# An attention and feed-forward block on eight cores: unit 1's rotary turn, unit 0's order and the feed-forward products rearranged

**Profile.** One profiled execution on the slowest core, in us unless ns is written; L12 is line 12 of the kernel. 1 busy time (PEld: TensorE's weight loads), 2 busy tenths in 40 slices (PEclk: granted clock), 3 DMA queues, 4 the chain that ended last, 5 costly groups with the idle time before them and its releaser, 6 DMA issues. The chain is left out here.

```text
span 397.2 us, 5567 instructions; the slowest of 8 cores (389.4 to 397.2 us)
## 1 busy us (share of the span) xinstructions
PE 354.2 (89%) x1710; PEld 242.7 (61%) x1710; DVE 245.6 (62%) x522; ACT 167.9 (42%) x324; POOL 218.0 (55%) x203
## 2 busy tenths in 40 slices
PE   3987857997799999999999999997999798979994
PEld 1675547665476567666666666674666564656562
DVE  3976753479647875696569567858595157602743
ACT  2341324543325444543454435453442455237651
POOL 5141624376638389838873896588438822655120
PEclk9998988999969999999999999999899899889999
DMA  7848406900088008701950194039101930000003
GB/s 213 221 135 193 101 1 144 201 2 2 1 194 179 0 1 189 159 0 11 233 128 3 30 226 91 0 68 229 25 0 11 230 78 0 1 2 1 2 0 106
DMA packets 17164, 33.86 MB, mean 85 GB/s; under 512 B 2800, under 2 KB 9968, under 8 KB 17136
## 3 DMA queue, kind: packets, MB, share of 16 engines
q1 hardware_dynamic: 17136, 33.51, 36.9%
HBM read 7.22 MB, written 1.05 MB: 21 GB/s over the span
## 5 line engine op out<-in xcount | busy, mean ns | idle before, releaser
L707 ACT ACTIVATE p_sb<-st_ps 128x512 f32<-128x512 f32 (+1 forms) x192 | 89.0, 488 | 117.1 <-PE st_ps L555 115.5
L951 POOL TENSOR_TENSOR acc<-acc,p_sb 128x1024 f32<-128x1024 f32 (+3 forms) x58 | 94.4, 1628 | 10.0 <-POOL acc L951 1.9
L929 POOL TENSOR_SCALAR_AFFINE_SELECT p_sb<-p_sb 128x256 f32<-128x256 f32 x64 | 31.5, 492 | 92.8 <-ACT p_sb L707 92.7
L554 PE MATMUL st_ps<-q,k 128*128 128x512 f32 (+1 forms) x192 | 75.1, 395 | 7.9 <-issue 4.6
L534 PE MATMUL g_ps<-k,q 128*128 128x256 f32 (+1 forms) x192 | 68.5, 392 | 9.5 <-DMA k<-parts 5.4
L570 PE MATMUL y_ps<-p_sb,v 128*64 128x512 f32 (+3 forms) x384 | 70.7, 502 | 0.7 <-POOL p_sb L929 0.7
L555 PE MATMUL st_ps<-q,k 65*128 65x512 f32 (+1 forms) x192 | 67.8, 357 | 0.0
L858 DVE TENSOR_REDUCE row_max_far<-g_ps 128x1 f32<-128x512 f32 x64 | 41.0, 682 | 31.3 <-PE g_ps L534 31.3
L554 PEld LDWEIGHTS st_ps<-q,k 128*128 128x128 f32 x192 | 37.1, 193 | 34.0 <-issue 22.5
L534 PEld LDWEIGHTS g_ps<-k,q 128*128 128x128 f32 x192 | 36.0, 193 | 22.6 <-DMA k<-parts 6.8
L570 PEld LDWEIGHTS y_ps<-p_sb,v 128*64 128x64 f32 x384 | 25.7, 138 | 36.7 <-issue 33.5
(11 more groups left out here) (84 smaller groups left out, 510.2 us busy)
## 6 DMA issues: line engine op xcount, KB each, us to landing
q<-parts SPq DMA_DIRECT2D x44, 256.0 KB, 6.0
k<-parts SPq DMA_DIRECT2D x44, 256.0 KB, 6.4
w_raw<-wqk SPq DMA_DIRECT2D x8, 256.0 KB, 7.3
out_acc<-x SPq DMA_DIRECT2D x2, 512.0 KB, 5.9
wv_raw<-wv SPq DMA_DIRECT2D x4, 256.0 KB, 6.6
wo_sb<-wo SPq DMA_DIRECT2D x1, 1024.0 KB, 8.7
q<-parts SPq DMA_DIRECT2D x8, 128.0 KB, 2.8
k<-parts SPq DMA_DIRECT2D x8, 128.0 KB, 2.7
```

Source lines behind the costliest of these rows:

```text
L554: mm(st, k1[s][:, h, P * j:P * j + P], q1[s][:, h, q], start=True, stop=False)
L707: A(probs(e), st_ps[e.n % 2][:, c0:HALF], ACT.Exp, scale=SCALE).then_inc(exp_done, 1)
L929: nc.gpsimd.affine_select(out=block_, in_=block_, compare_op=ALU.is_ge, fill=0.0, base=0, pattern=[[0, 2], [1, P]], channel_multiplier=-1) ...
L951: tt(a, a, pair(e.u, e.n, 0, HALF - c0), ALU.add).then_inc(acc_done, 1)
```

**Old kernel.**

| | before |
|---|---|
| median of 3 runs | 398.7 us |
| profiled execution's own time | 398.93 us |
| its span (slowest core; others 389.4 to 397.2) | 397.2 us |
| granted TensorE clock of that core, mean | 0.96 |
| TensorE (PE) busy | 354.2 us, 89% |
| VectorE (DVE) busy | 245.6 us, 62% |
| Pool busy | 218.0 us, 55% |
| ScalarE (ACT) busy | 167.9 us, 42% |

**Task.**

```python
xn = layernorm(x)                                   # rows of 256
proj = xn @ W_in.T + b_in                           # 16 heads, q, k, v of 64 each
q, k = rope(q), rope(k)                             # y_lo = lo*cos + hi*sin; y_hi = hi*cos - lo*sin
att = softmax(mask(q @ k.T * 64**-0.5))             # causal, 1024 x 1024 per head
attn = (att @ v) @ W_out.T + b_out
x_prev = shift xn by one row
xr, xk = mu * xn + (1 - mu) * x_prev                # one mu for r, one for k
ffn = sigmoid(xr @ W_r.T) * (relu(xk @ W_k.T)**2 @ W_v.T)
out = x + attn + ffn
```

**Change tried.**

- Unit 1's projections are read out of PSUM by ScalarE with the bias added (`lift`, into two idle slots of `p_sb`), multiplied by sine and cosine on Pool, and added on Pool. VectorE no longer turns unit 1. Unit 1's second half uses `acc` as its scratch, as unit 0's does.
- In `beginning`, `proj` and the turn are separate events; unit 1's second half is projected between the maxima; the bias product `bo` and the addition `xb` come behind `mt`; `wv` of unit 2 and `hi` of unit 1 come ahead of `mt`; the third run of warming matmuls is 6 instead of 10.
- Unit 0 takes the order of the other units (projections at steps 0, 1, 7 and 8 and not 4, 5, 8 and 9; its value projections at 2 and 11 and not 0 and 1).
- The first quarter's feed-forward products leave unit 0, its mix stays in `beginning`. All twelve products are in units 6 (seven) and 7 (five), and unit 6's maxima have their own places.
- A mix is four events of one instruction and not one event of four.

```diff
-WARM_FIRST, WARM_NEXT = 14, 10
+WARM_FIRST, WARM_NEXT, WARM_LAST = 14, 10, 6
+def mixes(f, steps):
+    return tuple((s, "ffx", f, part) for part, s in enumerate(steps))
 FFN_IN_UNIT = {
-    0: ((2, "ffk", 0), (3, "ffr", 0), (7, "ffv", 0)),
-    NP - 3: ((0, "ffs", 1), (2, "ffx", 1)),
-    NP - 2: ((1, "ffk", 1), (3, "ffr", 1), (5, "ffv", 1), (7, "ffs", 2), (8, "ffx", 2)),
-    NP - 1: ((0, "ffk", 2), (3, "ffr", 2), (4, "ffv", 2), (5, "ffs", 3), (6, "ffx", 3), (8, "ffk", 3), (10, "ffr", 3), (11, "ffv", 3)),
+    NP - 2: ((0, "ffk", 0, 0), (1, "ffr", 0, 0), (2, "ffv", 0, 0), (3, "ffs", 1, 0)) + mixes(1, (4, 4, 5, 5)) +
+            ((6, "ffk", 1, 0), (7, "ffr", 1, 0), (8, "ffv", 1, 0), (8, "ffs", 2, 0)) + mixes(2, (9, 9, 10, 10)) + ((11, "ffk", 2, 0),),
+    NP - 1: ((0, "ffr", 2, 0), (2, "ffv", 2, 0), (3, "ffs", 3, 0)) + mixes(3, (4, 4, 5, 5)) + ((7, "ffk", 3, 0), (8, "ffr", 3, 0), (11, "ffv", 3, 0)),
 }
+MAX_COUNTS = {NP - 2: (0, 0, 0, 0, 4, 4, 4, 2, 2, 4, 4, 0)}
 MAX_COUNT = (0, 0, 0, 4, 2, 3, 4, 2, 2, 4, 3, 0)
...
-        first_half, second_half = ((0, 1), (7, 8)) if u else ((4, 5), (8, 9))
+        for half, (first, second) in enumerate(((0, 1), (7, 8))):
...
-    work[2 if u else 0] += v_jobs[:1]
+    work[2] += v_jobs[:1]
...
-    work[11 if u else 1] += v_jobs[1:]
+    work[11] += v_jobs[1:] + ...
...
-    ev += [("xt", dict(half=0, c=c)) for c in range(CK)] + [("ln", dict(half=1)), ("xs", dict(half=0))] + warm(WARM_NEXT)
-    ev += proj(0, 0) + [("xt", dict(half=1, c=c)) for c in range(CK)] + [("xs", dict(half=1)), half_("radd", 0, 0), ("wv", dict(u=0))]
-    ev += warm(WARM_NEXT) + proj(1, 0)[:1] + [half_("hi", 0, 0), half_("lo", 0, 0), ("operands", dict(u=0, half=0))]
-    ev += proj(1, 0)[1:] + weights_of(1)[1:] + [half_("radd", 1, 0), v(0)] + proj(0, 1)[:1]
-    ev += [half_("hi", 1, 0), half_("lo", 1, 0), ("operands", dict(u=0, half=1))] + weights_of(2)[:1] + [("wvload", dict(u=2))]
-    ev += proj(0, 1)[1:] + [half_("radd", 0, 1), v(1), ("spread", {})] + mx(0, 8) + [v(2), ("bo", {})] + mx(8, 12) + [("ffs", dict(f=0))]
-    ev += mx(12, 16) + [v(3), half_("hi", 0, 1)] + mx(16, len(CHUNKS)) + [("mt", dict(u=0)), ("xb", {}), half_("lo", 0, 1)]
-    ev += proj(1, 1) + [half_("radd", 1, 1), ("wv", dict(u=2))] + weights_of(2)[1:2] + [half_("hi", 1, 1), half_("lo", 1, 1), ("ffx", dict(f=0))] + weights_of(2)[2:]
+    lifted = lambda half: [part_(kind, half, 1, part) for part in range(2) for kind in ("proj", "lift", "turn")]
+    ev += each("xt", 0) + each("xlo", 0) + [("ln", dict(half=1)), ("xs", dict(half=0))] + warm(WARM_NEXT)
+    ev += [part_("proj", 0, 0, 0), part_("turn", 0, 0, 0), part_("proj", 0, 0, 1)] + each("xt", 1) + each("xlo", 1)
+    ev += [part_("turn", 0, 0, 1), half_("radd", 0, 0), ("wv", dict(u=0))] + warm(WARM_LAST)
+    ev += [part_("proj", 1, 0, 0), part_("turn", 1, 0, 0), half_("hi", 0, 0), half_("lo", 0, 0), ("operands", dict(u=0, half=0))]
+    ev += [part_("proj", 1, 0, 1), part_("turn", 1, 0, 1), ("xs", dict(half=1))] + weights_of(1)[1:] + [half_("radd", 1, 0), v(0)] + lifted(0)
+    ev += [half_("hi", 1, 0), half_("lo", 1, 0), ("operands", dict(u=0, half=1)), half_("radd", 0, 1)] + weights_of(2)[:1] + [("wvload", dict(u=2))]
+    ev += [v(1)] + mx(0, 4) + [("spread", {})] + mx(4, 8) + lifted(1) + [half_("radd", 1, 1)] + mx(8, 12) + [v(2), ("ffs", dict(f=0))]
+    ev += mx(12, 16) + [v(3), half_("hi", 0, 1)] + mx(16, 20) + [("wv", dict(u=2)), half_("hi", 1, 1)] + weights_of(2)[1:2] + mx(20, len(CHUNKS))
+    ev += [("mt", dict(u=0)), ("bo", {}), ("xb", {}), half_("lo", 0, 1), half_("lo", 1, 1)] + [("ffx", dict(f=0, part=part)) for part in range(4)] + weights_of(2)[2:]
...
+            def do_lift(e):                                   # ScalarE
+                act.wait_ge(g_ready, e.job.after("g_ready"))
+                act.wait_ge(turns_in_0, 16 * N_PROJECTIONS[0])
+                A(lifted_of(e), g_ps[e.job.bank][:, :], ACT.Identity, bias=bqk_sb[:, e.u, e.part:e.part + 1]).then_inc(lifted, 1)
...
+            def do_turn(e):                                   # Pool
+                if e.u == 1:
+                    pool.wait_ge(lifted, e.before("lifted"))
+                    pool.wait_ge((turns_in_0, turns_in_1)[e.half], 16 * N_PROJECTIONS[e.half])
+                    pool.wait_ge(lo_ready, e.before("lo_ready"))
+                    turned = rope_of(e)
+                    cos, sin = (t[:, HALF * e.half:HALF * e.half + HALF] for t in (cos_sb, sin_sb))
+                    for into, turn in ((1, sin), (2, cos)) if e.part == 0 else ((0, cos), (3, sin)):
+                        tt(turned[:, into, :], lifted_of(e), turn, ALU.mult).then_inc(spun, 1)
...
-                if e.u >= 2:
+                if e.u >= 1:
                     tt(turned[:, 0, :], turned[:, 0, :], turned[:, 1, :], ALU.add)
```

More of the change, by code:

```diff
@@ L89, in at_least @@
     return max(count, 0)
+def mixes(f, steps):
+    return tuple((s, "ffx", f, part) for part, s in enumerate(steps))
 FFN_IN_UNIT = {
-    0: ((2, "ffk", 0), (3, "ffr", 0), (7, "ffv", 0)),
-    NP - 3: ((0, "ffs", 1), (2, "ffx", 1)),
-    NP - 2: ((1, "ffk", 1), (3, "ffr", 1), (5, "ffv", 1), (7, "ffs", 2), (8, "ffx", 2)),
-    NP - 1: ((0, "ffk", 2), (3, "ffr", 2), (4, "ffv", 2), (5, "ffs", 3), (6, "ffx", 3), (8, "ffk", 3), (10, "ffr", 3), (11, "ffv", 3)),
+    NP - 2: ((0, "ffk", 0, 0), (1, "ffr", 0, 0), (2, "ffv", 0, 0), (3, "ffs", 1, 0)) + mixes(1, (4, 4, 5, 5)) +
+            ((6, "ffk", 1, 0), (7, "ffr", 1, 0), (8, "ffv", 1, 0), (8, "ffs", 2, 0)) + mixes(2, (9, 9, 10, 10)) + ((11, "ffk", 2, 0),),
+    NP - 1: ((0, "ffr", 2, 0), (2, "ffv", 2, 0), (3, "ffs", 3, 0)) + mixes(3, (4, 4, 5, 5)) + ((7, "ffk", 3, 0), (8, "ffr", 3, 0), (11, "ffv", 3, 0)),
 }
+MAX_COUNTS = {NP - 2: (0, 0, 0, 0, 4, 4, 4, 2, 2, 4, 4, 0)}
 MAX_COUNT = (0, 0, 0, 4, 2, 3, 4, 2, 2, 4, 3, 0)
-assert sum(MAX_COUNT) == len(CHUNKS)
+assert all(sum(counts) == len(CHUNKS) for counts in (MAX_COUNT, *MAX_COUNTS.values()))
 ADDED_AT = [()] + [(s - 1,) for s in range(1, STEPS - 2)] + [(), (STEPS - 3, STEPS - 2)]
@@ L123, in slot @@
     if has_after_next:
-        first_half, second_half = ((0, 1), (7, 8)) if u else ((4, 5), (8, 9))
-        for half, (first, second) in enumerate((first_half, second_half)):
-            work[first].append(("proj", dict(half=half, part=0, u=nnu)))
-            work[second].append(("proj", dict(half=half, part=1, u=nnu)))
+        for half, (first, second) in enumerate(((0, 1), (7, 8))):
+            for part, s in enumerate((first, second)):
+                work[s] += [(kind, dict(half=half, part=part, u=nnu)) for kind in ("proj", "turn")]
             work[second + 1].append(("radd", dict(half=half, u=nnu)))
[L130 to L133, removed]
+        work[6].insert(0, ("hi", dict(half=0, u=nnu)))
+        work[6].insert(1, ("lo", dict(half=0, u=nnu)))
+        work[10].append(("hi", dict(half=1, u=nnu)))
         work[11].append(("lo", dict(half=1, u=nnu)))
@@ L136, in slot @@
         work[0].append(("wload", dict(u=u + 3)))
-        work[9 if u else 10].append(("whi", dict(u=u + 3)))
+        work[9].append(("whi", dict(u=u + 3)))
         last.append(("wlo", dict(u=u + 3)))
-    for s, kind, f in FFN_IN_UNIT.get(u, ()):
-        work[s].append((kind, dict(f=f)))
-    work[2 if u else 0] += v_jobs[:1]
+    for s, kind, f, part in FFN_IN_UNIT.get(u, ()):
+        if kind == "ffx" and s == 0:
+            work[s].insert(part, (kind, dict(f=f, part=part)))
+        elif kind != "ffk" or s < 11:
+            work[s].append((kind, dict(f=f, part=part)))
+    work[2] += v_jobs[:1]
     if has_next:
         work[11].append(("mt", dict(u=nu)))
-    work[11 if u else 1] += v_jobs[1:]
+    work[11] += v_jobs[1:] + [(kind, dict(f=f)) for s, kind, f, part in FFN_IN_UNIT.get(u, ()) if (s, kind) == (11, "ffk")]
     if u % 2 and u + 3 < NP:
@@ L168, in slot @@
     for s in range(STEPS):
-        count = MAX_COUNT[s] if has_next else 0
-        maxima = [("max", dict(idx=sum(MAX_COUNT[:s]) + k, u=nu)) for k in range(count)]
+        counts = MAX_COUNTS.get(u, MAX_COUNT) if has_next else [0] * STEPS
+        maxima = [("max", dict(idx=sum(counts[:s]) + k, u=nu)) for k in range(counts[s])]
         ev.append(("qk", dict(n=2 * s, u=u)))
@@ L189, in beginning @@
     half_ = lambda kind, half, u: (kind, dict(half=half, u=u))
-    proj = lambda half, u: [("proj", dict(half=half, part=part, u=u)) for part in range(2)]
+    part_ = lambda kind, half, u, part: (kind, dict(half=half, u=u, part=part))
     v = lambda k: ("vproj", dict(k=k, u=0))
@@ L193, in beginning @@
     warm = lambda n: [("warm", dict(n=n))]
+    each = lambda kind, half: [(kind, dict(half=half, c=c)) for c in range(CK)]
+    lifted = lambda half: [part_(kind, half, 1, part) for part in range(2) for kind in ("proj", "lift", "turn")]
     ev = [("exptable", {}), ("xload", dict(half=0)), ("xload", dict(half=1)), ("wload", dict(u=0)), ("turns", dict(half=0)), ("wvload", dict(u=0)),
@@ L236, in signals @@
```

(61 more changed lines are left out.)

**Predicted.** TensorE was taken to bound the kernel where it is fed, idling at the start and in unit 0. 398.7 - 6.5 - 4 - 5.7 + 4.7 = 387.2, with 1 us kept back for new waits: 388 us, 80% range 380 to 396.

**Outcome.** The kernel now needs 4.9% less time.

The changed kernel takes 380.4 us (median of 5 runs, 378.1 to 381.3) against 398.8 us before; the ratio is 0.951 (95% interval 0.947 to 0.956). Forecast were 388 us, a fall of 2.7%; the fall was 4.9%, 1.8 times as much, and 380.4 us is at the very edge of the stated range, 380 to 396 us. Times in the experiments come from other chips, on some of which executions of both kernels were lengthened by a lower clock on one die; the ratios leave those out, the medians do not.

What follows compares the result with a forecast made beforehand.

Steps and rivals of the forecast that it cites:

- the end: Unit 6: the 5.7 us of feed-forward products return, idle time absorbs 1 us, so 4.7 us are added.
- Unit 0's waits: Unit 0: the 2.3 us operand wait and the output projection's 2.4 us behind the turning mostly go, 4 us.
- The operand wait: Unit 0: TensorE's 2.3 us wait for operands should mostly go, counted within the 4 us.
- The clock, "taken as unchanged": TensorE's clock, 0.99 in unit 0's later stretch, was assumed to stay the same.
- The start: Ahead of unit 0: its exponentials come 6 to 7 us earlier, entered as 6.5 us.
- VectorE's gap between the maxima: Start: VectorE stands 5.32 us behind a value projection and the bias product; projections would now run under the maxima.
- The bias product: Start: eight matmuls of 256 columns, about 1.9 us, cover the transfer of the maxima.
- Pool's twelve passes: Start: Pool becomes the new chain, passes of about 1.3 to 1.6 us, done near 46 us.
- Feed-forward products: Three of 1.9 us each leave unit 0, 5.7 us; 4.7 us are added back in unit 6.
- such bursts: Mixes hold VectorE from maxima for 4 us at a time; splitting them into pieces is worth little.
- The way to slower that was named: Slow Pool multiplications hold ScalarE's copies; start gains nothing, crowded unit 6 loses 6 us: 401 us; slower overall 0.06.

**Why the prediction was right in direction and too small in size.**

The main cause of the fall from 398.8 to 380.4 us is the order of unit 0, above all the steps at which unit 2 is projected there: it had TensorE wait in unit 0, and with the waits came a half clock. With those steps alone put back into the changed kernel the mean core span rose by 10.4 of the 20.3 us that the change brought, and the time was 388.5 us; TensorE idled 6.2 us in unit 0 and not 0.8. With the whole old order of unit 0 put back the time was 391.7 us and the mean span 13.0 us up, 1.3 of them ahead of unit 0, where nothing differs. The new start alone brought 7.9 us, the move of the feed-forward products about 2, which is within the scatter of such means.

By places the forecast was 6.5 us less ahead of unit 0, 9.7 less in unit 0, nothing in units 1 and 5, and 4.7 more at the end. The mean spans show 4.4 less, 13.4 less, 3.1 and 3.3 less, and 4.5 more. So the direction is not luck, as each named part moved the way that was said; the size failed in unit 0 and in the two units that were left out.

Point by point:

- **Unit 0's waits, forecast as 4 us: this is the term that failed.** The forecast counted the 2.3 us in which TensorE waited for operands and the output projection's 2.4 us, and rounded down. Between two kernels that differ in nothing but the order of unit 0 (both with the new start and the old places of the feed-forward products) units 0 and 1 took 9.4 us less: 5.3 us of idle time in unit 0, 3.1 us in unit 1, where the clock rose from 0.92 to 1.00, and 1 us of unit 0's busy time. The idle time is the output projection's 2.4 us, and 0.7 and 2.1 us at the border of units 0 and 1. The forecast left these two out; the profile calls the longer one "issue". The operand wait, which it counted, is gone on seven of eight cores with the new start alone.
- **The clock, "taken as unchanged": wrong.** Before, unit 1 ran at a mean granted clock of 0.92 on seven of eight cores and 0.96 on the other, with 1.0 us of idle time; after, at 1.00 on all, and 3.1 us shorter. The forecast took the clock from the stretch of 80 to 110 us, where it was 0.99. The low stretch, 109.6 to 116.4 us on the slowest core, came right behind the waits, and the next row of the same view of the kernel before shows it, with 0.75 us of idle time (its columns: length, busy time of PE, PEld, DVE, ACT and POOL, clock, DMA share, GB/s):

```profile
110.00:150.00 40.00, 39.25 (x190) 27.05 (x190) 27.38 (x58) 17.35 (x35) 24.06 (x23) 0.92 0.42 93
```

- **The start, forecast as 6.5 us: 4.4 us before the first exponential.** VectorE's gap between the maxima shrank from 5.3 to 3.1 us and ScalarE's copies left the way, as said. Two sizes were off. The bias product was taken as eight matmuls, like one feed-forward product, 1.9 us; it is sixteen and took 3.7 us (53.7 to 57.4 us), as it had taken 3.6 us before, longer than the 1.9 us from the issue of a maxima row to the first scores at the border of units 0 and 1 before. Pool's twelve passes ended at 50.5 and not 46 us. The new start alone, with the old order and the old places of the products, brought the first exponential forward by 4.1 us and took 3.0 us out of unit 0; that is 7.1 of its 7.9 us, and the rest lies in later units.
- **Feed-forward products: net 1 us forecast, about 2 us measured in the spans, none that the ratios can tell.** 5.7 us were to leave unit 0 and 4.7 to return. With only the feed-forward work put back unit 0 grew by 4.1, unit 5 by 3.1, and units 6 and 7 shrank by 4.7. The return was sized about rightly (+4.5 us in all in the changed kernel). Unit 5 was missed: one burst of four mixes, 4.4 us on VectorE, stood ahead of its maxima. The forecast named such bursts and called them worth little; without that mix unit 5 is 3.3 us shorter, 1.9 us of it idle time and the rest the clock, 0.97 against 1.00. Whether mixes in pieces matter by themselves was not tried.
- **The way to slower that was named, slow multiplications on Pool holding the start and a crowded unit 6, did not come.** Pool's multiplications took 1.3 us each with one pair at 3.5 us, and unit 6 with seven products lengthened by 3.6 us without losing its rhythm.

The waits came with a low clock behind them: on the slowest core before, TensorE waited 0.7 us and 2.1 us between 105.4 and 108.8 us, and the granted clock then stood at 0.5 for 6.8 us; 194 matmuls of unit 1 were busy for 40.4 us where they later took 37.6. The two levels are 1.2 and 2.4 GHz, as the Trainium skill has it under "TensorE: Matmul & The Clock Gate", Part 1; the trace agrees, with 0.5 and 1.00 as its only values in these executions. Over the profiled cores the tally is this. Where the 0.7 and the 2.1 us stood at the border (the kernel before, the whole old order, the new start alone) unit 1 began at the half clock on 24 of 24 cores. Where only one wait of 1.4 to 1.6 us stood there, since the value projection came behind the maxima row, it did so on 3 of 16, with the output projection's 2.4 us still ahead. Where the projections had their new steps it did so on none of 24. That the border's waits bring the low clock in unit 1 is what this tally suggests; it is not shown by a run that changed them and nothing else.

The low clock in unit 1 is the smaller part. With unit 2's projections alone at their old steps in the changed kernel unit 1 ran at 1.00 on seven of eight cores, and the kernel still lost 10.4 us, most of it as idle time of unit 0. And it can come elsewhere: with the value projection put behind the maxima row in the kernel before, five cores had unit 1 at 1.00 but unit 0 at 0.87 to 0.90, part of it at the output projection's 2.4 us, and the gain was between nothing and 4 us, according to the measure.

The parts also need each other. The new projection steps alone in the kernel before brought 7.1 us, the new start alone 7.9 us, and the new start with the whole new order of unit 0 (375.4 against 393.6 us) 18.2 us: with the old start the early projection runs into a wait of 7.1 us for its weights, on every core. The 3.2 us by which the two alone fall short of both together are not much more than the scatter of such means. The whole old order and the old projections alone (386.3 and 383.7 us) differ in the value projections only. Of the 2.6 us 1.3 are the scatter ahead of unit 0, and 1.4 lie in unit 1, where the clock is 0.92 on all cores in the one and 1.00 on seven in the other.

**What to carry to other kernels.**

Read the clock one stretch beyond the wait: in these traces a matmul stretch with hardly any idle time and a granted clock below 1.00 had waits just ahead of it, and its loss belongs to their account. Where one stage of a repeated pattern has an order of its own, compare it row by row with the stages that run well, here 49 us against 38; a copy in a strict queue (ScalarE's turned half) ahead of a tiny one on the path (the maxima row) is worth a look even if both are short (1.06 and 0.25 us here). Take a wait filed under "issue" as unexplained, not as nothing.

**What the runs showed of the hardware.**

- A VectorE subtraction of two float32 inputs, 128x1024, took 1.23 us as the median and 3.11 us at 92.56 us of the kernel before. Beside it Pool's timeline has

```profile
92.20 2.39 POOL L951 TENSOR_TENSOR acc<-acc,p_sb 128x1024 f32<-128x1024 f32 x1
94.55 1.39 POOL L929 TENSOR_SCALAR_AFFINE_SELECT p_sb<-p_sb 128x256 f32<-128x256 f32 x1
```

  The cut took 1.39 us there and 0.41 us as the median. Pool's two-input addition is the larger part: on this core five more of the 16 subtractions ran beside 1.73 us of such an addition and took 2.82 us each, while five that ran beside 0.86 us of a cut took 1.23 us. The Trainium skill says in "GPSIMD Engine Reference", Key points, that Pool shares its SBUF interfaces with VectorE and that they contend when VectorE has two SBUF inputs; the trace agrees.
- A half clock can move rather than go. The value projection's new place in the kernel before left unit 1 at 1.00 on six cores and took five of them to 0.87 to 0.90 in unit 0.
- The half clock came behind waits of 2.1 us and 0.7 us in a stretch that was otherwise dense (24 of 24 cores), seldom at the border behind one of 1.6 us (3 of 16), and at the output projection's wait of 2.4 us in 14 of the 40 cores that had it.
